# Short matmuls over zeros between the opening products of a dynamic convolution

**Profile.** One profiled execution on the slowest core, in us unless ns is written; L12 is line 12 of the kernel. 1 busy time (PEld: TensorE's weight loads), 2 busy tenths in 40 slices (PEclk: granted clock), 3 DMA queues, 4 the chain that ended last, 5 costly groups with the idle time before them and its releaser, 6 DMA issues.

```text
span 298.7 us, 3989 instructions; the slowest of 8 cores (297.9 to 298.8 us)
## 1 busy us (share of the span) xinstructions
PE 267.4 (90%) x1416; PEld 138.9 (47%) x1416; DVE 215.2 (72%) x346; ACT 221.1 (74%) x308; POOL 158.0 (53%) x118
## 2 busy tenths in 40 slices
PE   0003899999999999999999999999999999999996
PEld 0002354455555555555555555555555555555554
DVE  2788897999879999996998969629898331222203
ACT  1001789999699798787986997877977997778730
POOL 0300210499563027684589687545597776655440
PEclk9999999999999999999999999999999999999999
DMA  7999935997996756665735577311330333333134
GB/s 168 312 331 329 324 139 148 314 332 202 350 279 224 245 169 196 225 205 195 246 123 168 203 247 248 124 60 65 123 113 10 136 118 116 126 123 123 65 133 173
DMA packets 29971, 56.23 MB, mean 188 GB/s; under 512 B 1280, under 2 KB 27392, under 8 KB 29952
## 3 DMA queue, kind: packets, MB, share of 16 engines
q1 hardware_dynamic: 17808, 34.88, 37.2%
q10 hardware_dynamic: 12144, 21.10, 19.0%
HBM read 30.29 MB, written 25.69 MB: 187 GB/s over the span
## 4 chain that ended last, share of the span: by engine, by line
PE 88%; DMA 5%; SPq 3%; DVE 2%; issue 1%; ACT 0%; DVEq 0%
PE product L1018 13%; PE product L1019 13%; PE product L1042 13%; PE product L1033 13%; PE product L1038 13%; PE product L1017 13%; DMA x_ring<-x 5%; SPq L304 3%; PE product L1066 2%; PE product L1056 2%; PE product L1061 2%; PE product L1083 1%; PE product L1009 1%; PE product L1008 1%; PE product L1007 1%
## 5 line engine op out<-in xcount | busy, mean ns | idle before, releaser
L952 POOL TENSOR_TENSOR x_ring<-x_ring,y 128x448 f32<-128x448 f32 x100 | 152.1, 1539 | 98.6 <-ACT y L366 98.1
L366 ACT ACTIVATE y<-product,out_bias,out_scale 128x448 f32<-128x448 f32 x100 | 71.4, 718 | 27.9 <-PE product L1019 19.7
L723 DVE TENSOR_TENSOR x_lo<-x_norm,x_hi 128x1792 f16<-128x1792 f32 x27 | 59.9, 2219 | 43.4 <-ACT x_hi L357 43.4
L347 ACT ACTIVATE x_norm<-x_ring,norm_bias,norm_scale 128x448 f32<-128x448 f32 x108 | 80.5, 751 | 0.0
L1019 PE MATMUL product<-x_hi,w_lo 128*128 128x448 f16 x200 | 70.5, 352 | 0.0
L1018 PE MATMUL product<-x_lo,w_hi 128*128 128x448 f16 x200 | 70.5, 352 | 0.0
L1017 PE MATMUL product<-x_hi,w_hi 128*128 128x448 f16 x200 | 70.5, 352 | 0.0
L524 DVE BATCH_NORM_STATS2 chunk_stats<-x_ring 128x6 f32<-128x448 f32 x84 | 45.4, 608 | 0.0
L357 ACT ACTIVATE x_hi<-x_norm 128x1792 f16<-128x1792 f32 x26 | 44.1, 1696 | 0.8
L1033 PE MATMUL product<-x_hi,w_hi 128*128 128x448 f16 x200 | 41.9, 352 | 0.0
L1042 PE MATMUL product<-x_lo,w_hi 128*128 128x448 f16 x200 | 41.9, 352 | 0.0
(11 more groups left out here) (120 smaller groups left out, 200.9 us busy)
## 6 DMA issues: line engine op xcount, KB each, us to landing
out<-x_ring ACTq DMA_DIRECT2D x23, 896.0 KB, 3.9
x_ring<-x SPq DMA_DIRECT2D x21, 896.0 KB, 6.7
x_ring<-x SPq DMA_DIRECT2D x11, 448.0 KB, 11.0
weight<-wt SPq DMA_DIRECT2D x8, 512.0 KB, 15.8
out<-x_ring SPq DMA_DIRECT2D x4, 896.0 KB, 8.3
x_ring<-x SPq DMA_DIRECT2D x6, 224.0 KB, 12.5
out<-x_ring SPq DMA_DIRECT2D x3, 224.0 KB, 2.0
params<-par SPq DMA_DIRECT2D x1, 326.0 KB, 14.4
```

The lines of the kernel that those rows point to most:

```text
L347: ins = nc.scalar.activation(xn[:, f % 2, t], ring(f)[:, t], ACT.Identity, bias=nbias[:, b % 2, t:t + 1], scale=nscale[:, b % 2, t:t + 1])
L366: nc.scalar.activation(y[:, place(f) % 2, t], acc[k % BANKS][:, 0:COLS], ACT.Identity, bias=obias[:, t:t + 1], scale=oscale[:, f // CHUNKS ...
L723: nc.vector.tensor_tensor(lo_of(f), norm_of(f), hi_of(f), ALU.subtract).then_inc(lo_ready, 1)
L952: nc.gpsimd.tensor_tensor(ring(f)[:, t], ring(f)[:, t], y[:, place(f) % 2, t], ALU.add).then_inc(add_done, 1)
```

**Starting point.**

| what | value |
|---|---|
| time, median of 2 runs | 301.87 us (301.54 to 302.21) |
| the profiled execution's own time | 301.01 us |
| its span, slowest core (all cores 297.9 to 298.8) | 298.7 us |
| TensorE matmuls, busy | 267.4 us, 90% of the span, 1416 matmuls |
| TensorE weight loads | 138.9 us, 1416 loads |
| VectorE, ScalarE, GpSimd busy | 215.2, 221.1, 158.0 us |
| DMA | 56.23 MB, mean 188 GB/s |
| granted TensorE clock, mean of each core | 0.999 or 1.000 |

**Task.**

```python
# x: (32, 512, 56, 56); after a group norm with 32 groups, xg = gn(x)
pooled = mean(xg, axis=(2, 3))
h = relu((pooled @ fc_w.T - abn_m) * (abn_g / sqrt(abn_v + EPS)) + abn_b)
ch_att, fl_att = sigmoid(h @ ch_w.T + ch_b), sigmoid(h @ fl_w.T + fl_b)
kn_att = softmax(h @ kn_w.T + kn_b, axis=1)
agg_w = einsum('bk,koc->boc', kn_att, weight)          # 4 kernels of 512 x 512, mixed per image
y = einsum('bchw,boc->bohw', xg * ch_att, agg_w) * fl_att
inv = bn_g / sqrt(bn_v + EPS)
return x + (y - bn_m) * inv + bn_b
```

**Change tried.** A tile of zeros (128 x 128, f16) is set at the start by VectorE. After each of the first 48 matmuls of `high`, `weight_low` and `low` in the order of the program, TensorE runs a matmul of the same weights over these zeros into the first 128 columns of the same bank, which adds zero to the sum; the last matmul of a `low` gets none and isn't counted. The 48 reach into `weight_low(0, 2)`. The waits of the load queue are as before.

```diff
+        zeros = sb("zeros", [P, P], f16)
...
+            step(nc.vector.memset(zeros[:, :], 0.0))
             step(nc.vector.memset(mv[:, :, :], 0.0))
...
+            PACED = range(0, 48)
+            count = [0]
+
+            def pace(bank, weights):
+
+                if count[0] in PACED:
+                    nc.tensor.matmul(bank[:, 0:P], weights, zeros[:, :], start=False, stop=False)
+                count[0] += 1
+
             def high(f, o, tiles=range(CT)):
...
                     nc.tensor.matmul(bank(f, o), whi[:, 0, o, t], hi_of(f)[:, t], start=(t == 0), stop=False)
+                    pace(bank(f, o), whi[:, 0, o, t])
 
             def weight_low(f, o, tiles=range(CT)):
                 pe.wait_ge(first_wlo_ready, o + 1)
                 for t in tiles:
                     nc.tensor.matmul(bank(f, o), wlo[:, 0, o, t], hi_of(f)[:, t], start=False, stop=False)
+                    pace(bank(f, o), wlo[:, 0, o, t])
 
             def low(f, o):
                 pe.wait_ge(lo_ready, f + 1)
                 for t in range(CT):
                     ins = nc.tensor.matmul(bank(f, o), whi[:, 0, o, t], lo_of(f)[:, t], start=False, stop=(t == CT - 1))
+                    if t < CT - 1:
+                        pace(bank(f, o), whi[:, 0, o, t])
                 ins.then_inc(mm_done, 1)
```

**Predicted.** The prediction took TensorE to bound the kernel: 48 added matmuls at about 65 ns each, 3.1 us, less 0.2 to 0.4 us absorbed by gaps, the rest on the path, gave 304.7 us, range 303.6 to 306.8.

**Effect.** Slower: a run takes 0.95% more time than it did.

The changed kernel takes 303.73 us (median of 11 runs, 303.13 to 305.17); the kernel before, measured beside it, takes 300.94 us (10 runs). The ratio is 1.0095, 95% interval 1.0078 to 1.0113: 2.8 us slower, clear of noise and within 2%.

A forecast was written before the change was run, and what follows sets the result against it.

The forecast's parts named there:

- TensorE sets the end: After 59 us: TensorE never waits, so nothing downstream gives the added time back; no size given.
- The price of a short matmul: In the opening: each of the 48 added matmuls of 128 columns costs about 65 ns.
- floor of 55 ns: Per added matmul: 128 columns at the last tile's pace take some 55 ns, 2.6 us for 48.
- cap of 99 ns: Per added matmul: the next product's weight load, recorded at 99 ns, can hide only under the short matmul; 4.8 us.
- the term 3.1 us: In the opening: cost of the 48 added matmuls at about 65 ns each, before gaps absorb any.
- The gaps: In the opening: waits like the 0.18 us one on VectorE absorb 0.2 to 0.4 us of the added time.
- The loads of image 1: Load queue: those waiting for finished products start some 3 us later, as do the products needing them; no new wait.
- The strongest way to the other side: TensorE's later stream: held by transfers that later loads thin out, giving 300 us or less.
- The zeroing: At the start on VectorE: it falls in that engine's first waits for loads; no size given.

**Why the prediction was right.**

**The cause.** The change costs what 48 matmuls of 128 columns take on TensorE, the engine that bounds the kernel: 56 ns each, 2.69 us, of which waits in the opening swallow 0.2 us. The opening, from the first product to the first matmul of chunk 2, grew from 20.04 to 22.51 us; what follows, up to the last matmul, took 237.03 to 237.06 us on every core before and after. With 32 columns of zeros in place of 128 the opening grew by 1.07 us, with 256 by 5.02 us.

**TensorE sets the end.** The prediction held that nothing after 59 us would give time back, since TensorE never waits there. That stood in every kernel that was run: the stretch from chunk 2 to the last matmul is 237.03 to 237.06 us, whether it begins at 57.74 or at 64.14 us.

**The price of a short matmul was too high.** The prediction took about 65 ns, between a floor of 55 ns from the columns and a cap of 99 ns from the recorded length of a weight load; it measured 56 ns, and the term 3.1 us should have been 2.69. The step that failed is the cap: it took the recorded length of a weight load as time by which the next product could be held up, and put some 10 ns of it into each short matmul. With 32 columns of zeros in place of 128 the load for the next product starts at 39.20 us with a record of 0.10 us, and the product that needs it starts at 39.22 us.

The Trainium skill, "TensorE: Matmul & The Clock Gate", section "Back-to-back issue gap", gives N/2.4 + 2.5 ns for an isolated matmul at the full clock, and about 25 ns for 64 columns or fewer. By that rule, as an estimate, 128 columns cost 56 ns, 256 cost 109 ns and 448 cost 189 ns; the traces here agree, with 56, 109 and 189 ns, and with 25 ns at 32 columns. The same section of the Trainium skill puts a sustained stream of loads and matmuls of 128 columns at about 81 ns each, by which, as an estimate, the 48 would have cost 3.9 us. The pairs here, short beside long, do not show it: 56 ns.

On the same page of the Trainium skill, the section "LDWEIGHTS (loading the stationary operand)" gives 128/1.2, about 107 ns, for a load of 128 columns; by that, as an estimate, the 48 would have cost 5.1 us had the load set the distance. It did not: the loads of this stretch have records of 95 to 99 ns, and with 32 columns a load and the short matmul together took 25 ns. The Trainium skill's section "Architectural detail: the array is 16× 32×32, not 1× 128×128", on that page too, says that a matmul can begin before its weight load completes. The trace with 32 columns agrees: the product at 39.22 us starts inside the record of its load, 39.20 to 39.30 us.

**The gaps.** The prediction let 0.2 to 0.4 us be absorbed by gaps like one of 0.18 us before the first low-weight products; it was 0.2 us, but 0.17 of that in another gap, a wait for the high weights of the third output tile, which went from 0.19 to 0.02 us on every core. So the size came right by luck. The 0.18 us wait belonged to core 4 alone, the core whose timeline the prediction read (the page it read was that of core 3); the opening of core 4 was 20.40 us where the others had 20.04 to 20.07.

**The loads of image 1.** They were forecast some 3 us later without a new wait. On core 4 the six that wait for TensorE's progress went out 1.3 to 2.0 us later (the first at 46.63 in place of 45.33 us, the last at 58.72 in place of 56.69 us), on core 3 1.8 to 2.6 us later, and no wait of TensorE came of it. With four of these waits shortened by one product and a fifth taken out, those loads went out 0.4 to 2.1 us earlier again on core 4; the time was 303.77 us and the opening unchanged.

**The strongest way to the other side**, a later stream held by transfers that later loads thin out, would have given 300 us or less. It did not occur: that stream neither shortened nor lengthened, at 237.03 to 237.06 us.

**The time.** 304.7 us was forecast, 2.8 us over the 301.87 us known then; it is 303.73, 2.8 us over the 300.94 us measured beside it. The agreement is better than the steps, and in part luck: the 48 matmuls were priced 0.4 us too high, and only 2.47 us of the 2.8 is shown by the trace. The two profiled executions, 301.01 and 303.53 us, are 2.52 us apart; the other 0.3 us stands between the medians alone and stays open. The kernels with 32 and 256 columns, and the one with the earlier loads, show an excess too (1.35 against 1.07, 5.40 against 5.02, 2.55 against 2.47 us), every one within its interval, and the kernel before itself had medians of 300.94 and 301.22 us in two sets of runs. The start of the first product ranges from 37.59 to 39.62 us over the cores and kernels. The zeroing was not run alone, but it delayed nothing that the trace shows: on core 3 it took 0.11 us at 0.81 us, and VectorE then waited 2.88 us for its first load.

**What to carry to other kernels.**

Where TensorE is full to the end, an added matmul is charged at its distance to the next one, not at its recorded length; take the distance from pairs of starts of another width in the same trace. An insertion is given back only in waits that the trace already has in that stretch, and only where it does not push back the end of the wait as well: here three of the 48 filled 0.17 us. Such waits are worth checking on several cores, since the one core that was read may have one that the others lack, and in the distances between starts, since the wait that mattered here was not marked as idle time. Slowing the engine that meters the loads moves both together, so later loads need not mean a new wait.

**What had not been expected.**

A weight load with a record of 95 to 99 ns leaves so little behind that the next product starts 25 ns after a 32-column matmul. The recorded lengths of the weight loads here give no bound for how closely matmuls can follow each other. And 32 columns cost 25 ns where the slope of the wider ones (189 ns at 448, 109 at 256, 56 at 128) leads to about 16: below some width between 128 and 32 columns, narrowing a matmul gains less than its columns.
